# A fused Perceiver layer: a new order of work in the RWKV steps and in the experts' last gathers

## The edit

On Pool, the scatters of chunks 0 and 1 stand elsewhere among the low parts of steps 3 and 4, and the third norm's root is taken before the difference of step 3. Expert 7's two weight splits go from Pool to DVE (`split_last`). On ACT, the routed columns come before the mixes in step 4; the receptance gates and the scores come behind all squares in the other steps; `rw_high(1)` and the exponent come before `front_high`. On DVE, ranks are compared from the logits, in a function of their own, ahead of `front_low` and `time_end`; the softmax's sum and quotient (`gates`) follow, and for the last chunk they run behind the routing table. On PE, the receptance rows of steps 1 to 3 stand between the key products, `W_out` comes before value rows 2 and 3, and the scores of step 4 directly behind the transposes. At the end Pool gathers both experts' rows before it adds, and ACT does the first weighting.

```diff
@@ rwkv_pool, step @@
                 if s < NC:
+                    if s == NC - 1:
+                        scatter(0, 0)
                     if cm:
                         k2_lo_of(range(3))
...
-                    if s >= 3:
-                        scatter(s - 3, 0)
                     if tm:
                         rw_lo_of(1)
-                    if s >= 3:
-                        scatter(s - 3, 1)
+                    if s == NC - 1:
+                        scatter(0, 1)
...
                         euv_of(s + 1, 0)
+                    if s == NC - 1:
+                        third_rs()
                     if tm:
                         pool.wait_ge(h2_t, s + 1)
                         difference(d2T, h2T).then_inc(d2_t, 1)
-                    if cm:
+                    if cm and s < NC - 1:
                         third_rs()
+                    if s == NC - 1:
+                        scatter_tile(1, 0, 0)
+                        scatter_tile(1, 0, 1)
                 elif s == NC:
-                    pool.wait_ge(h2_n, NC)
-                    split_w1(NE - 1)
+                    scatter_tile(1, 0, 2)
+                    scatter_tile(1, 0, 3)
                     for f in range(FC):
                         k2_lo_of([f])
-                        scatter_tile(1, f // CT, f % CT)
+                        if f < CT:
+                            scatter_tile(1, 1, f)
+                    pool.wait_ge(w1_ready, 1)
+                    load_w1(NE - 2)
+                    pool.wait_ge(w2_ready, 1)
+                    load_w2(NE - 2)
+                    scatter(2, 0)
                     third_rs()
-                    scatter(2, 0)
                     scatter(2, 1)
@@ rwkv_scalar, step @@
+                if s == NC:
+                    routed_columns()
                 if cm:
                     for m in range(2):
...
-                if rt:
-                    third_norm()
-                    act.wait_ge(x3_ps, r + 1)
-                    for k in range(KC):
-                        ins = a.activation(x3T[:, k], PS[:, 2 + k], ACT.Copy)
-                    ins.then_inc(x3_out, 1)
+                if rt and s != NC:
+                    routed_columns()
                 if cm:
+                    if s == NC:
+                        scores_out()
                     relu(0)
                     for f in range(1, FC + 1):
                         square(f - 1)
+                        if f == 3 and s == NC:
+                            channel_gates()
...
+                    if s < NC:
+                        channel_gates()
+                        if rt:
                             scores_out()
...
                     front_rows(s + 1)
+                if tm and s:
+                    rw_high(1)
+                if rt and s < NC:
+                    exponent()
+                if nx:
                     front_high(s + 1)
                 if tm and s:
                     first_norm(s)
-                if tm:
+                if s == 0:
                     rw_high(1)
-                if rt and s < NC:
-                    exponent()
@@ rwkv_vector @@
+            def ranks(c):
...
+                dve.wait_ge(lg_out, c + 1)
+                of_j, of_e = logits[:, tiles].unsqueeze(2).to_broadcast(full), logits[:, tiles].unsqueeze(3).to_broadcast(full)
                 own.mark(v.tensor_tensor(cmp1, of_j, of_e, ALU.is_gt))
...
+            def split_last(f32, loaded, at_col, form, ready, **sizes):
+                dve.wait_ge(loaded, 16)
+                w = experts[:, NE - 1, at_col:at_col + W2_AT].rearrange(form, a=2, **sizes)
+                own.link(v.tensor_scalar(w[:, :, HI], f32, WS, None, ALU.mult))
+                v.scalar_tensor_tensor(w[:, :, LO], f32, WS, w[:, :, HI], ALU.mult, ALU.subtract).then_inc(ready, 1)
@@ rwkv_vector, step @@
+                if s == NC:
+                    places(s - 3)
                 if cm:
...
-                if s in (NC - 1, NC):
+                if s == NC - 1:
                     places(s - 3)
...
                     wkv_ratio(s, 1)
+                if rt:
+                    ranks(r)
+                    gates_shift(r)
+                    if s <= NC:
+                        gates(r)
+                if s == NC:
+                    dve.wait_ge(h2_n, NC)
+                    dve.wait_ge(mix2_lo, 4 * NC)
+                    split_last(w1f, w1_in, 0, "p (k a f) -> p k a f", w1_ready, k=KC)
+                    places(r)
+                    split_last(w2f, w2_in, W2_AT, "p (f a d) -> p f a d", w2_ready, f=FC)
+                if s > NC:
+                    places(r)
                 if nx:
                     front_low(s + 1)
-                if rt:
-                    gates_shift(r)
-                if s >= NC:
-                    gates(r)
-                if s > NC:
-                    places(r)
                 if tm:
                     time_end(s)
                 if cm:
                     channel_end(s, c)
-                if s == NC:
-                    places(r)
-                if rt and s < NC:
-                    gates(r)
@@ rwkv_tensor, step @@
                     transposed((2, 3), xn3[:, r % 2], x3_ps)
+                    if s == NC:
+                        choose(r)
...
-                    rows_out(2, lambda i: [... mix216 ..., w(k, WR2, D)) for k in range(KC)], r2_ps)
-                if rt:
+                    if s == NC:
+                        channel_rows(range(CT))
+                    else:
+                        for f in range(3, FC):
+                            key(f)
+                            if f < FC - 1:
+                                channel_rows([f - 3])
+                if rt and s != NC:
                     choose(r)
                 if cm and s < NC:
-                    for f in range(3, FC):
-                        key(f)
                     value_rows([0, 1])
                 if nx:
                     first_rows(s + 1)
-                if cm and s < NC:
-                    value_rows([2])
                 if tm:
...
                 if cm and s < NC:
-                    value_rows([3])
+                    value_rows([2, 3])
...
-                    takers(r)
+                        if f == 2:
+                            takers(r)
@@ moe_pool @@
             def combine(n, c):
-                pool.wait_ge(gather_in[n][c], CT * 16)
-                for t in range(CT * c, CT * (c + 1)):
-                    k = own.mark(g.tensor_scalar(gathered[:, n, t], gathered[:, n, t], weight[:, n, t:t + 1], 0.0, ALU.mult, ALU.add))
-                pool.wait_ge(pool_step, k)
+                pool.wait_ge(weighted, c + 1)
                 g.tensor_tensor(x_all[:, tiles], x_all[:, tiles], gathered[:, n, tiles], ALU.add).then_inc(first_added, 1)
...
-            for c in range(NC):
-                combine(0, c)
             for c in range(NC):
                 tiles_stored(c + 1)
                 gather(1, c)
+            for c in range(NC):
+                combine(0, c)
@@ moe_scalar @@
             expert_tiles(act, step)
+            for c in range(NC):
+                act.wait_ge(gather_in[0][c], CT * 16)
+                for t in range(CT * c, CT * (c + 1)):
+                    ins = a.activation(gathered[:, 0, t], gathered[:, 0, t], ACT.Copy, scale=weight[:, 0, t:t + 1])
+                ins.then_inc(weighted, 1)
@@ moe_vector, behind the routing table @@
+            gates(NC - 1)
             own.link(v.tensor_tensor_scan(flat(order), flat(group), flat(taken), 0.0, ALU.mult, ALU.add))
```

More of the change, by code:

```diff
@@ L440, in step @@
                     scatter(NC - 1, 1)
-                    pool.wait_ge(back_ready, 1)
-                    split_w2(NE - 1)
                     pool.wait_ge(routed_sent[NC - 1], 2 * CT * 16)
                     pool.sem_inc(chunks_in, 1)
+                    pool.wait_ge(back_ready, 1)
             euv_of(0, 0)
@@ L533, in exponent, with routed_columns, channel_gates @@
                     a.activation(chunk, chunk, ACT.Exp).then_inc(sm_exp, 1)
+                def routed_columns():
+                    third_norm()
+                    act.wait_ge(x3_ps, r + 1)
+                    for k in range(KC):
+                        ins = a.activation(x3T[:, k], PS[:, 2 + k], ACT.Copy)
+                    ins.then_inc(x3_out, 1)
+                def channel_gates():
+                    for p in range(2):
+                        act.wait_ge(r2_ps, c * 2 + p + 1)
+                        a.activation(r2N[:, 2 * p:2 * p + 2], PS[:, 2 + p].rearrange("p (a n) -> p a n", a=2), ACT.Tanh,
+                                     scale=0.5 / WS).then_inc(r2_out, 1)
+                if s == NC:
+                    routed_columns()
                 if cm:
@@ L555, in step @@
                         square_hi(f - 1)
[L556 to L560, removed]
+                        if f == 1 and s == NC:
+                            exponent()
                         if f == 4 and tm:
```

(39 more changed lines are left out.)

## The program it belongs to

```python
x = x + xattn(layernorm(x), ctx, ctx)            # 16 heads of 16
# RWKV block on z = layernorm(x)
h = rmsnorm(z) * ln1;  xk, xv, xr = mixes of h and h shifted by one token
k, v, r = xk @ W_key, xv @ W_value, sigmoid(xr @ W_recept)
y = z + (r * wkv_scan(k, v)) @ W_out
h = rmsnorm(y) * ln2;  xk, xr = mixes
x = x + y + sigmoid(xr @ W_recept2) * (square(relu(xk @ W_key2)) @ W_value2)   # 256 -> 1024 -> 256
# 8 experts, two per token
gate = softmax(layernorm(x) @ w_gate.T)
scores, idx = top_k(gate, 2)
x = x + sum_e cw[t, e] * (gelu(n @ W1[e] + b1[e]) @ W2[e] + b2[e])             # n = layernorm(x), 256 -> 1024 -> 256
```

## Baseline

| | |
|---|---|
| median of 3 runs | 1127.01 us (1126.87 to 1127.71) |
| profiled execution | 1127.51 us, span 1125.7 us |
| PE busy | 947.0 us (84%) |
| DVE busy | 715.1 us (64%) |
| ACT busy | 554.6 us (49%) |
| POOL busy | 742.9 us (66%) |
| mean granted TensorE clock | 0.923 of full speed |
| chain that ended last | PE 65%, DVE 12%, POOL 11%, ACT 5%, issue 5% |

### One profiled run, no edit

How to read it: one execution, slowest core, us unless ns; L and a number is a source line. 1 busy time by engine, 2 the same in 40 slices (tenths; PEclk the granted TensorE clock), 3 DMA queues, 4 the chain that set the end, 5 groups by cost and what they waited for, 6 DMA issues and landing times.

```text
span 1125.7 us, 27381 instructions
## 1 busy us (share of the span) xinstructions
PE 947.0 (84%) x9069; PEld 720.0 (64%) x9070; DVE 715.1 (64%) x1433; ACT 554.6 (49%) x1186; POOL 742.9 (66%) x1032
## 2 busy tenths in 40 slices
PE   4656899999999999997659797884926999999993
PEld 3334677777777777775334554453625888888883
DVE  5423577777777777777487585886155666753343
ACT  0332466666666666664315465462514455454550
POOL 8489766666666666665227475656848999980495
PEclk9877899999999999999679898987967999999997
DMA  8001133332232222283000000200113554531325
GB/s 302 1 19 53 38 93 91 88 89 79 79 87 81 79 79 79 80 229 90 1 1 1 1 1 1 75 5 33 66 55 115 173 167 138 167 107 56 107 79 168
DMA packets 96410, 91.58 MB, mean 81 GB/s; under 512 B 4592, under 2 KB 89712, under 8 KB 96112
## 3 DMA queue, kind: packets, MB, share of 16 engines
q1 hardware_dynamic: 51824, 46.98, 13.8%
q0 software_dynamic: 7424, 25.17, 6.9%
q10 hardware_dynamic: 37120, 18.88, 6.2%
HBM read 53.79 MB, written 37.22 MB: 81 GB/s over the span
## 4 chain that ended last, share of the span: by engine, by line
PE 65%; DVE 12%; POOL 11%; ACT 5%; issue 5%; DMA 1%; POOLq 0%; DVEq 0%; SPq 0%; ACTq 0%
PE PS L1315 10%; PE PS L1296 9%; PE PS L803 9%; PE PS L1797 6%; PE PS L1826 6%; PE PS L1814 6%; PE PS L1787 5%; PE PS L1841 4%; POOL arena L315 2%; PE PS L901 2%; PE PS L1845 1%; DVE arena L1711 1%; PE PS L820 1%; PE PS L1755 1%; ACT arena L1590 1%
## 5 line engine op out<-in xcount | busy, mean ns | idle before, releaser
L1590 ACT ACTIVATE arena<-PS 128x640 f16<-128x640 f32 x128 | 90.0, 704 | 184.3 <-PE PS L1845 184.3
L803 PE MATMUL PS<-arena 128*128 128x512 f16 (+1 forms) x768 | 151.4, 360 | 16.9 <-POOL arena L315 8.8
L1250 DVE TENSOR_TENSOR arena<-arena 128x1024 f16<-128x1024 f32 x46 | 107.3, 2352 | 89.2 <-ACT arena L1137 89.0
L1692 DVE SCALAR_TENSOR_TENSOR arena<-PS,arena 128x640 f16<-128x640 f32 x128 | 105.4, 824 | 73.3 <-ACT arena L1590 73.3
L803 PEld LDWEIGHTS PS<-arena 128*128 128x128 f16 x768 | 78.7, 103 | 84.1 <-POOL arena L315 9.8
L1315 PE MATMUL PS<-arena 128*128 128x256 f16 x1104 | 126.9, 276 | 1.6 <-DVE arena L1204 1.6
L315 POOL TENSOR_TENSOR arena<-arena 128x512 f16<-128x512 f32 (+1 forms) x64 | 85.4, 1353 | 60.5 <-ACT arena L515 28.9
L1721 DVE TENSOR_REDUCE arena<-PS 128x2 f32<-128x514 f32 x128 | 88.6, 692 | 57.5 <-PE PS L1814 57.5
L1296 PE MATMUL PS<-arena 128*128 x1104 | 124.3, 273 | 0.1
L1315 PEld LDWEIGHTS PS<-arena 128*128 x1104 | 108.9, 99 | 15.5 <-issue 2.0
L1296 PEld LDWEIGHTS PS<-arena 128*128 128x128 f16 x1104 | 107.7, 98 | 13.1 <-issue 0.4
(11 more groups left out here) (237 smaller groups left out, 1837.5 us busy)
## 6 DMA issues: line engine op xcount, KB each, us to landing
routed<-arena ACTq DMA_DIRECT2D x16, 1152.0 KB, 6.1
arena<-in_ctx_t SPq DMA_DIRECT2D x64, 257.0 KB, 2.8
arena<-in_w POOLq DMA_DIRECT2D x16, 1024.0 KB, 6.3
returned<-arena SPq DMA_DIRECT2D x1, 5888.0 KB, 27.8
arena<-routed SPq DMA_DIRECT2D x23, 256.0 KB, 2.7
returned<-arena SPq DMA_DIRECT2D x23, 256.0 KB
arena<-in_b SPq DMA_DIRECT2D x23, 128.0 KB, 2.9
arena<-in_w_all SPq DMA_DIRECT2D x1, 2312.0 KB, 12.1
```

The costliest lines, as they stand in the source:

```text
L803: ins = te.matmul(out, lhs(a), rhs(b), start=n == 0, stop=n == last)
L1250: v.tensor_tensor(hid16[:, par, f, LO], gel[:, f], hid16[:, par, f, HI], ALU.subtract).then_inc(g_lo, 1)
L1692: v.scalar_tensor_tensor(PT[:, LO], PS[:, 6:8].rearrange("p a n -> p (a n)")[:, 0:5 * P], P_SCALE, PT[:, HI], ALU.mult, ALU.subtract).then ...
```

## Timing with the edit

Run time went down by 2.8%.

The changed kernel takes 1095.77 us (median of 4 runs, 1094.56 to 1097.94) against 1127.36 us of the kernel before on the same chip: a ratio of 0.972, 95% interval 0.9701 to 0.9738, or 31.6 us less. The prediction was 1100 us, 1087 to 1112.

What follows compares the result with a forecast made beforehand. Mid-kernel, the prediction took PE as the limit only between waits, with DVE nearly full in parts of each step. Savings of 7 + 7 + 9 + 1.4 + 6.9 = 31 us, taken as 27, gave 1100 us, range 1087 to 1112.

Steps and rivals of the forecast that it cites:

- Steps 1 and 2: RWKV steps 1 and 2: earlier `W_out`, interleaved receptance rows and moved ranks save 7 us in each step.
- The term of 4.9 us: Before `W_out` in steps 1 and 2: PE idles about 4.9 us for ACT's late rounding; each step regains that.
- Steps 3 and 4: Around step 4: earlier `W_out`, routing first, no ranks before mixes, splits off Pool end channel 3 9 us sooner.
- routing first: Step 4: routing columns ahead of the mix roundings, so the routing norm waits less; part of the 9 us.
- The last step: Last step: comparing ranks from the logits starts the comparisons sooner and saves 1.4 us.
- The end: Kernel end: Pool gathers both experts' rows before adding, so DVE's 16 adds of about 0.42 us end 6.9 us sooner.
- The give-back of 4 us: Parts of each step: DVE, nearly full, gives some gain back, so 27 us is taken instead of 31.
- The rival: ACT waits in order for DVE's ranks and routing transposes, 6 us each in four steps: 1144 us; slower 0.04.
- forecast sum of 31 us: Whole kernel: 7 + 7 + 9 + 1.4 + 6.9 = 31 us saved at best overlap.

## Looking back

### Why the prediction was right, and which of its terms were not

**The main cause.** PE stood idle for 2.25 us before the products for `W_out` in steps 1 and 2 and then did them at a mean granted clock of 0.61, in 4.46 us, because ACT rounded the second half of `r*wkv`, which these products read, last, behind the next chunk's eviction and the first norm. Rounding it right behind the front rows, and doing `W_out` before value rows 2 and 3, made the kernel before 12.6 us faster with nothing else changed (ratio 0.9888, 0.9871 to 0.9904). Undone in the changed kernel it cost 13.1 us by the ratios, 14.4 between the medians. That is two fifths of the 31.6 us. The idle time and the slow products account for about 8 of it, in steps 1 and 2. Another 5.9 us of it, by the trace, came in step 3, where PE had not been idle before `W_out`: there one of DVE's four mixes of 128x512 had taken 4651 ns in the kernel before, which held back ACT's routing norm and through it PE; with `W_out` early all four took about 745 ns, PE waited 2.4 us less, and its next matmuls took 7.43 us instead of 9.94.

The rest is in small parts: in the changed kernel the receptance rows between the keys are worth 3.0 us, ranks ahead of the second norm 2.9, the order of the end 4.8. Each of these prices is a difference of two ratios whose intervals are about 0.17% to either side, so it is good to some 2 to 3 us, and the two of about 3 us are hardly clear of that. Together with the 12.6 us they make 23.3. The other 8.3 were not pinned to one part: step 4's order was undone only as a whole (7.9 us, most of it behind the stretch that it was meant for), and Pool's new places for the scatters and the move of expert 7's splits to DVE were not undone at all.

**Steps 1 and 2, forecast 7 us each (4.9 for the wait before `W_out`, 2 for the receptance rows and the ranks), 14 together.** They gave 4.8 and 7.8, 12.6 together, divided otherwise than forecast. The term of 4.9 us was misread: it was the distance between the transposes and `W_out` in the chain of waits, and PE filled 2.6 us of it with value row 2, which is not saved by doing it later. Only 2.25 us were idle. What made the early `W_out` alone worth 3.7 and 4.4 us all the same is a second term that the forecast left out: the 24 products, in 2.79 us at full clock instead of 4.46. 2.25 + 1.67 is 3.9 us. In step 1 the forecast also missed the next limit: with the rounding at the head of ACT's list it waits for DVE, which ends `r*wkv` only at 634.02 us in the changed kernel, and PE is idle for 2.35 us there. The earlier feed from the receptance rows runs into that same wait, and undoing it moved step 1 by 0.3 us and step 2 by 2.5. Undoing the ranks' new place moved step 1 by less than 0.2 us and step 2 not at all. In the kernel with `W_out` alone the idle time at this place was 0.40 us, since PE came to it later: a wait that two parts of a change both shorten is paid back only once.

**Steps 3 and 4, forecast 9 us.** They gave 11.8 between the second norm's transposes of step 2 and the last value rows. Of these, 5.6 us lie ahead of the second norm's transposes of step 3, where the early `W_out` alone in the kernel before gave 5.9, by the shorter wait for the routing norm told above. The forecast named three more things: routing first, no ranks ahead of the mixes, expert 7's splits off Pool. From the second norm's transposes of step 3 to step 4's first keys it was 15.06 us before and 11.99 after. This goes with the ranks: in the kernel before PE waited 5.39 us for them there, and with the ranks put back behind the channel's end the stretch took 14.68 us. Routing first shows no gain: with step 4's list put back in the old order on ACT and PE, the value rows ended at 795.14 us instead of 795.30. The last 3.1 us lie between the first keys and the last value rows. The kernel with the old order of step 4 kept the weight splits on DVE, and there between the start of the first value rows (779.27) and their end lie 15.9 us, where the kernel before, with scatters behind all eight low parts, needed 17.1 (802.07 to 819.16). Its first value rows also lacked the wait of 2.18 us for the receptance gates of the kernel before. What the splits' leaving Pool is worth by itself was not tried, so that share stays open.

**The last step, forecast 1.4 us, since the ranks are compared from the logits.** Right: from the routing transposes to the comparison it was 8.36 us before (827.99 to 836.35) and 6.99 after (804.24 to 811.23), 1.37 us less. The comparison no longer waits for the maximum, the exponent and the quotient, and the exponent, the sum and the quotient come beside or behind the counts.

**The end, forecast 6.9 us, since Pool gathers both experts' rows before it adds.** Right in its mechanism, and 1.9 us too large: it gave 5.05. Pool's gathers left the end, as forecast: with the old end put back, the stretch from the last tile's output to the last add was 14.05 us, against 9.08 in the changed kernel. The mis-sized term is the 16 adds on DVE, taken at 0.42 us each, 6.6 in all. They took 8.48 us: the first add took 2547 ns, the others about 472, and Pool's adds ran until 1084.75 us beside it. The Trainium skill, page SBUF — State Buffer, section Who interferes with whom, says that a DVE instruction with two inputs in SBUF contends with a GpSimd instruction that reads SBUF. The trace agrees: the slow add has both inputs in SBUF, starts at 1082.48 us and ends 0.3 us behind Pool's. With the old end put back Pool's adds were over before DVE's began, and all 16 took 476 to 485 ns.

**The give-back of 4 us, forecast for a DVE that is nearly full.** It did not show. The stages add up to 31.9 us, and only 0.5 us was lost ahead of step 1; DVE's share of the last chain rose only from 12% to 14%. That the forecast sum of 31 us before the give-back came so near is partly luck: the wait before `W_out` was counted at twice its size, the faster clock was left out, steps 3 and 4 gave 2.8 us more than forecast and the end 1.9 less.

**The rival, ACT waiting in its list for DVE's ranks, up to 1144 us.** The wait is there, and small. In step 3 of the changed kernel ACT stood idle before the exponent until DVE was through with ranks and the softmax's shift, and the first norm stood behind it:

```profile
746.71 0.23 ACT L542 ACTIVATE arena<-arena 128x32 f32<-128x32 f32 x1 [3.75 <-DVE arena L683]
746.85 2.06 ACT L482 ACTIVATE arena<-arena 128x256 f32<-128x256 f32 x4
...
748.99 1.29 DVE L771 SCALAR_TENSOR_TENSOR arena<-PS,arena 128x512 f32<-128x512 f32 x2 [1.40 <-ACT arena L482]
```

DVE waited 1.40 us for the norm. With ranks back at the end of DVE's chain step 3 was 2.0 us shorter, but the stretch from there to the last value rows 3.9 us longer, and the kernel as a whole took 2.9 us more.

### What to carry to other kernels

When an engine that bounds a stage is idle, look for the short instruction at the end of another engine's list that releases it: here a 0.6 us rounding behind 3 us of other work held PE up twice, by about 3.9 us each time, of which 1.7 were the slower clock of the products behind the gap. Measure the gap on the idle engine's own timeline: the distance between two pieces of a chain of waits can hold work of that engine. Then look up what the moved piece will wait for next, and count a wait once even if two parts of the change shorten it. An undone part in the changed kernel and the same part alone in the kernel before are two different prices; here the totals agree (13.1 and 12.6 us), but not the stages: undone it cost 1.4 us in step 1 and 7.6 in step 2, alone it gave 3.7 and 4.4. And an instruction that starts sooner can also miss a collision elsewhere, as the slow mix of step 3 shows, so compare the durations of single instructions and not only the waits.

### What the runs showed of the hardware

The same 24 matmuls of 128x256 f16 took 2.79 us at a mean granted clock of 1.00 and 4.46 to 4.78 us at 0.56 to 0.61, so part of the slow stretches ran at the lower level of 1.2 GHz. The idle time just ahead did not decide it by itself: behind 2.25 us of idle time in the kernel before they were slow, and behind 2.35 us in step 1 of the changed kernel they were fast. In both places 27 value products had run slowly earlier (5.06 us in the kernel before, 4.79 in the changed one), but in the kernel before 24 more, in 2.78 us at 1.00, lay between them and the idle time. What decides is not shown. The rows of the changed kernel:

```profile
627.57 4.79 PE L947 MATMUL PS<-arena 128*128 128x256 f16 x27 [1.06 <-POOL arena L315]
...
635.96 2.79 PE L843 MATMUL PS<-arena 128*128 128x256 f16 x24 [2.35 <-POOL arena L315]
```

A DVE add of 128x256 f32 took 2547 ns instead of 472 beside a Pool add of 128x1024; with no Pool add beside them all 16 took 476 to 485 ns. A DVE mix of 128x512 f32 took 4651 ns beside Pool's low parts of 128x512, and its three neighbours about 745.
